# A graph attention layer on one core: the mean of the rows by 32 small matmuls ahead of the first stage instead of a running sum in the middle

## The chip, the core and the metric

The kernel runs on one core of a Trainium2 chip. The metric is the device time of one execution in microseconds; before the change the median of three runs is 197.99 us (197.77 to 198.34). TensorE (PE; its weight loads are PEld) multiplies, VectorE (DVE), ScalarE (ACT) and GpSimd (POOL) work elementwise, SyncE (SP) only issues DMAs. The engines run side by side, each through its own list of instructions in order, and wait for one another on semaphores.

## The reference

```
h = relu(layernorm(x))                     # x is 4096 x 128
H = h @ W_fc + b_fc
s_src = H @ w_att[:128];  s_dst = H @ w_att[128:]
scores = s_src[:, None] + s_dst[None, :] + b_att
scores = where(A > 0, scores, -1e9)        # A is 4096 x 4096, int32
out = x + softmax(scores, axis=1) @ H
```

The softmax over a row does not depend on s_src or b_att, as they add the same to every allowed entry. So the weight of node j is w_j = exp(d_j - max d), with d_j the part of s_dst that comes from h, and row i is the sum of w_j H_j over its neighbours, divided by the sum of w_j over its neighbours. A row without a single neighbour gets the plain mean of H over all nodes; for that case the kernel needs mean(h) and mean(h) @ W_fc.

## The kernel before, in words

**Tiling.** x, its relu and so on lie in SBUF as 32 tiles of 128 nodes (T = 32). The 4096 output columns of the transposed adjacency are cut into 8 blocks of 512, and these into three groups of 4, 3 and 1 blocks (GROUPS), one PSUM bank per block. A unit is one tile of source nodes by one group: 32 units of 1 MB, 32 units of 768 KB, and 8 units that take four tiles of the last block each, 72 in all. SP loads units into a ring of 10 slots and refills a slot once its mask is made (L236 to L240). DVE turns a unit of int32 into a mask of 0 and 1 (L377), in one of 4 mask buffers, and may do so once PE is through with the pair of units that used it.

**Before the first unit.** DVE takes the statistics of x (L432), computes the reciprocal standard deviation `rstd` for all 32 tiles (L443 to L456), and then the dot product of each relu tile with the attention vector (L462, 32 times). ACT makes the relu tiles beside that (L302, one increment of relu_ready each). PE has little to do here: two matmuls for the attention vector (L606, L607), then a transpose of `d_max` (L611) and a matmul with `d_top` (L613) that spread the maximum over all partitions. From that come w_j on ACT (L305), `w_over_std` on DVE (L475), the weighted tiles (L315), and their splitting into a high part and a low part (L391, L320, L394).

**The first and later units.** Per pair of units PE runs, for each tile and block, a matmul with the high part as the stationary operand and the mask as the moving one (L630), one with the low part (L636), and the denominators from the same masks (L652). What stands after each pair is fixed by the loop at the end of PE's list: den_columns (L666) turns the denominators of the group before, and products (L676) multiplies the summed blocks of the group before by W_fc.

**The mean.** In group 1, DVE adds relu * rstd over the 32 tiles into `row_sum`, four tiles per unit in units 0 to 7 of the group (L525 and the line ahead of it), folds the four partial sums, and PE multiplies with a matrix of 1/N (`ps_mean`, L688, after the pair that begins at local 8), DVE copies it, and PE multiplies by W_fc (`ps_mean_H`, L691, local 10). DVE copies that to `mean_H` at local 14. The results of group 0 (result_of, L414 and L422) read it, at local 16 to 22; the products of group 0 stand on PE at local 12 to 18.

Here local is the number of a unit within its group, and n its number among all. On PE `relu_ready`, `v_in_psum` and the like are the names of semaphores. An ordinary fp32 matmul of the program is two LDWEIGHTS and two MATMUL instructions in the trace (L666, one call of which has four matmuls, shows 8 of each); the matmuls of L630 and L636 are one of each.

Of the kernel before, what the change touches and what calls it, by code (L numbers as in the profile page):

```python
# [40 lines left out]
def gnn_kernel(nc, x, adj_0, adj_1, adj_2, adj, w_fc, w_fc_t, b_fc, w_att, a_att, b_att, out):  # L41
# [24 lines left out]
    with ExitStack() as ctx:  # L66
# [15 lines left out]

        row_sum = weighted[:, 0, :].rearrange("p (t d) -> p t d", t=PER)
        ones_over_n = weighted[:, 1, 0:P]
# [65 lines left out]
        ps_mean = bank[:, 7, P:2 * P]  # L150
        ps_mean_H = bank[:, 7, 2 * P:3 * P]
# [20 lines left out]
        relu_ready = sem("relu_ready")  # L172
        d_max_ready = sem("d_max_ready")
# [22 lines left out]
        row_sum_ready = sem("row_sum_ready")  # L196
# [166 lines left out]
        def _(dve):  # L363
# [89 lines left out]
            for i in range(3):  # L453
                link(nc.vector.tensor_tensor(newton[:], rstd[:], rstd[:], ALU.mult))  # L454
                link(nc.vector.tensor_tensor(newton[:], newton[:], minus_half_var[:], ALU.mult))  # L455
                link(nc.vector.scalar_tensor_tensor(out=rstd[:], in0=newton[:], scalar=1.5, in1=rstd[:],  # L456
                                                    op0=ALU.add, op1=ALU.mult))
            dve.wait_ge(v_in_psum, 1)
# [26 lines left out]
            for n in range(MASKS, LAST):  # L485
# [5 lines left out]
                if n == 11:  # L491
                    nc.vector.tensor_reduce(neg_min[:], d_raw[:], AX_X, ALU.min, negate=True).then_inc(neg_min_ready, 1)
                if n == 12:
# [9 lines left out]
                if n in range(14, 14 + CHUNKS):  # L503
                    rows = x_sb[:, (n - 14) * PER:(n - 13) * PER, :]
                    link(nc.vector.tensor_tensor(rows, rows, b_row[:].unsqueeze(1).to_broadcast([P, PER, D]), ALU.add))
                if n == 25:
# [11 lines left out]
                if g == 1:  # L518
                    if local < CHUNKS:
                        for i in range(PER):  # L520
                            t = local * PER + i
                            if local == 0:
                                last = nc.vector.tensor_scalar(row_sum[:, i, :], relu[:, t, :], rstd[:, t:t + 1], None, ALU.mult)
                            else:
                                last = nc.vector.scalar_tensor_tensor(out=row_sum[:, i, :], in0=relu[:, t, :], scalar=rstd[:, t:t + 1],  # L525
                                                                      in1=row_sum[:, i, :], op0=ALU.mult, op1=ALU.add)
                        link(last)
                    if local == CHUNKS:
                        inverse_of(0)
                        nc.vector.memset(ones_over_n, 1.0 / N)  # L530
                        link(nc.vector.tensor_tensor(row_sum[:, 0:2, :], row_sum[:, 0:2, :], row_sum[:, 2:4, :], ALU.add))
                        nc.vector.tensor_tensor(row_sum[:, 0, :], row_sum[:, 0, :], row_sum[:, 1, :], ALU.add).then_inc(row_sum_ready, 1)
                    if local == 12:
                        dve.wait_ge(mean_in_psum, 1)
                        nc.vector.tensor_copy(mean_wide[:], ps_mean).then_inc(mean_wide_ready, 1)
                    if local == 14:
                        dve.wait_ge(mean_H_in_psum, 1)
                        link(nc.vector.tensor_copy(mean_H[:], ps_mean_H))
                    if local in (16, 18, 20, 22):
                        result_of(0, (local - 16) // 2, results_ready)  # L540
# [62 lines left out]
        def _(pe):  # L603
# [3 lines left out]
            nc.tensor.matmul(ps_v[:, D:2 * D], a_wide[:, 1, :], w_T[:], start=True, stop=True).then_inc(v_in_psum, 1)  # L607

# [71 lines left out]
            for n in range(0, LAST, 2):  # L680
# [5 lines left out]
                if g == 1 and local == 8:  # L686
                    pe.wait_ge(row_sum_ready, 1)
# [75 lines left out]
```

## Time and profile before

| | |
|---|---|
| median of three runs | 197.99 us |
| time of the profiled execution | 197.99 us |
| its span, first to last instruction | 196.2 us |
| busy: PE, PEld, DVE, ACT, POOL | 160.4, 111.4, 143.1, 31.8, 3.4 us |
| mean granted TensorE clock over the span | 0.985 |
| DMA | 71.81 MB, mean 366 GB/s |

The span lies within the time of the execution; 1.8 us are outside it. Busy times overlap, as the engines run side by side, and the end of a matmul is modelled, so the starts of following matmuls tell more than the durations. In the page's map of 40 slices of 4.9 us, PE is nearly idle in the first six, and fully busy from the seventh or eighth to the 38th; the DMA engines are full from the second or third slice to the 35th.

### The profile page before, as it was taken

How to read it: one execution, taken by the hardware profiler on the slowest of the kernel's cores; microseconds unless marked ns; L12 is line 12 of the kernel's file. 1: busy time of each engine (PE TensorE's matmuls, PEld its weight loads, DVE VectorE, ACT ScalarE, POOL GpSimd, SP SyncE). 2: the span in 40 equal slices, each digit the busy share in tenths (PEclk: the TensorE clock that was granted, in tenths of full speed). 3: DMA queues.
4: the chain of work that ended last, by engine and by line, in shares of the span. 5: the costliest groups of instructions: out<-in, count | busy, mean ns of one | idle time of the engine just before them, and what ended most of it. 6: DMA issues, size and time to landing. Idle time of an engine off the chain costs nothing.

```text
span 196.2 us, 2471 instructions
## 1 busy us (share of the span) xinstructions
PE 160.4 (82%) x867; PEld 111.4 (57%) x867; DVE 143.1 (73%) x361; ACT 31.8 (16%) x86; POOL 3.4 (2%) x19
## 2 busy tenths in 40 slices
PE   0200017999999999999999999999999999999950
PEld 0100015676776667777675766677775666777740
DVE  1768989599958878585558998568995646569751
ACT  2657009378100000000005000000000003000010
POOL 2000002000000000000000000000000000000000
PEclk9999999999999999999999999999999999999995
DMA  5899999999999999999999999999999999961201
GB/s 172 201 383 428 424 421 426 413 424 424 416 424 416 423 421 421 421 419 420 414 420 417 416 415 415 421 414 418 416 416 422 426 423 424 408 233 59 83 29 55
DMA packets 14414, 71.81 MB, mean 366 GB/s; under 512 B 1856, under 2 KB 2880, under 8 KB 9408
## 3 DMA queue, kind: packets, MB, share of 16 engines
q1 hardware_dynamic: 11952, 69.21, 86.3%
q10 hardware_dynamic: 2448, 2.43, 3.9%
q8 instruction: 7, 0.11, 0.2%
q14 instruction: 7, 0.06, 0.1%
HBM read 69.54 MB, written 2.10 MB: 365 GB/s over the span
## 4 chain that ended last, share of the span: by engine, by line
PE 81%; DVE 9%; DMA 5%; SPq 1%; ACT 1%; issue 1%; DVEq 0%
PE bank L630 34%; PE bank L636 30%; PE bank L652 10%; DMA x_sb<-x 5%; PE bank L676 4%; DVE low L462 4%; PE bank L666 1%; DVE stats L432 1%; SPq L233 1%; DVE x_sb L414 1%; DVE x_sb L422 0%; ACT weighted L315 0%; DVE newton L455 0%; DVE rstd L456 0%; DVE newton L454 0%
## 5 line engine op out<-in xcount | busy, mean ns | idle before, releaser
L377 DVE TENSOR_SCALAR mask<-ring 128x2048 fp32r<-128x2048 int32 (+1 forms) x70 | 76.1, 1102 | 35.4 <-PE bank L652 30.7
L630 PE MATMUL bank<-mask,high 128*128 128x512 f32 x256 | 79.9, 414 | 1.9 <-ACT high L320 1.9
L636 PE MATMUL bank<-mask,low 128*128 128x512 f32 x256 | 75.3, 396 | 0.0
L630 PEld LDWEIGHTS bank<-mask,high 128*128 128x128 f32 x256 | 46.7, 192 | 21.4 <-issue 10.2
L636 PEld LDWEIGHTS bank<-mask,low 128*128 128x128 f32 x256 | 49.0, 192 | 11.1
L333 ACT COPY sums_T<-bank 128x512 f32<-128x512 f32 x8 | 4.2, 597 | 130.5 <-PE bank L636 130.5
L652 PE MATMUL bank<-mask,w_cols 128*32 128x512 bf16 x256 | 22.8, 392 | 0.0
L611 PE MATMUL bank<-ident,d_max 128*1 128x128 f32 x1 | 0.4, 370 | 19.4 <-DVE d_max L466 19.4
L432 DVE BATCH_NORM_STATS2 stats<-x_sb 128x6 f32<-128x128 f32 x32 | 6.8, 280 | 6.7 <-DMA x_sb<-x 6.6
L652 PEld LDWEIGHTS bank<-mask,w_cols 128*32 128x32 bf16 x256 | 4.3, 94 | 12.7 <-issue 12.7
L611 PEld LDWEIGHTS bank<-ident,d_max 128*1 128x1 f32 x1 | 0.1, 79 | 19.7 <-issue 19.7
L315 ACT ACTIVATE weighted<-relu,w_over_std 128x128 f32<-128x128 f32 x32 | 10.4, 393 | 0.8 <-DVE w_over_std L475 0.3
L302 ACT ACTIVATE relu<-x_sb,neg_mean 128x128 f32<-128x128 f32 x32 | 9.6, 391 | 3.7 <-DVEq L438 3.7
L422 DVE SCALAR_TENSOR_TENSOR x_sb<-bank,inv_den,x_sb 128x128 f32<-128x128 f32 x32 | 9.0, 345 | 0.8
L676 PEld LDWEIGHTS bank<-w_sb,sums_T 128*128 128x128 f32 x64 | 7.7, 191 | 3.3 <-issue 2.7
L414 DVE SCALAR_TENSOR_TENSOR x_sb<-mean_H,is_empty,x_sb 128x128 f32<-128x128 f32 x32 | 9.1, 346 | 0.0
L676 PE MATMUL bank<-w_sb,sums_T 128*128 128x128 f32 x64 | 9.0, 286 | 0.1
L525 DVE SCALAR_TENSOR_TENSOR weighted<-relu,rstd,weighted 128x128 f32<-128x128 f32 x28 | 7.9, 344 | 0.0
L462 DVE SCALAR_TENSOR_TENSOR low<-relu,v_rows 128x128 fp32r<-128x128 f32 x32 | 6.9, 284 | 0.0
L606 PE MATMUL bank<-w_T,a_wide 128*128 128x128 f32 x2 | 0.8, 486 | 6.9 <-DVE a_wide L441 6.9
L320 ACT CAST high<-high_bits 128x512 fp32r<-128x512 f32 (+2 forms) x10 | 5.3, 533 | 5.9 <-DVE high_bits L391 5.9
L394 DVE TENSOR_TENSOR low<-weighted,high_bits 128x512 fp32r<-128x512 f32 (+2 forms) x10 | 5.9, 586 | 0.3
(80 smaller groups left out, 46.5 us busy)
## 6 DMA issues: line engine op xcount, KB each, us to landing
ring<-adj SPq DMA_DIRECT2D x39, 1024.0 KB, 16.0
ring<-adj SPq DMA_DIRECT2D x32, 768.0 KB, 15.4
x_sb<-x SPq DMA_DIRECT2D x8, 256.0 KB, 6.4
out<-x_sb ACTq DMA_DIRECT2D x7, 256.0 KB, 6.7
ring<-adj SPq DMA_DIRECT2D x4, 256.0 KB, 19.3
out<-x_sb ACTq DMA_DIRECT2D x4, 64.0 KB, 1.8
a_row<-w_att ACTq DMA_DIRECT2D x1, 128.0 KB, 7.8
w_T<-w_fc_t ACTq DMA_DIRECT2D x1, 64.0 KB, 3.6
```

What stands on the lines that cost most here:

```text
L302: nc.scalar.activation(relu[:, t, :], x_sb[:, t, :], ACT.Relu, bias=neg_mean[:, t:t + 1]).then_inc(relu_ready, 1)
L315: last = nc.scalar.activation(weighted[:, u % 2, at], relu[:, t, :], ACT.Copy, scale=w_over_std[:, t:t + 1])
L377: nc.vector.tensor_scalar(mask[:, n % MASKS, 0:cols], ring[:, n % RING, 0:cols], 0.0, None, ALU.is_gt).then_inc(masks_ready, 1)
L414: nc.vector.scalar_tensor_tensor(out=row, in0=mean_H[:], scalar=is_empty[:, col], in1=row, op0=ALU.mult, op1=ALU.add).then_inc(vector_chai ...
L422: last = nc.vector.scalar_tensor_tensor(out=row, in0=bank[:, OUT_BANK + k % 2, m * D:(m + 1) * D], scalar=inv_den[:, col], in1=row, op0=AL ...
L432: last = nc.vector.bn_stats(stats[:, t, :], x_sb[:, t, :])
L462: last = nc.vector.scalar_tensor_tensor(out=low[:, t, :], in0=relu[:, t, :], scalar=1.0, in1=v_rows[:, 1, :], op0=ALU.mult, op1=ALU.mult, ...
L525: last = nc.vector.scalar_tensor_tensor(out=row_sum[:, i, :], in0=relu[:, t, :], scalar=rstd[:, t:t + 1], in1=row_sum[:, i, :], op0=ALU.mu ...
L630: nc.tensor.matmul(bank[:, b, :], high[:, t, :], mask[:, n % MASKS, cols], start=(t == 0), stop=False)
L636: last = nc.tensor.matmul(bank[:, b, :], low[:, t, :], mask[:, n % MASKS, cols], start=False, stop=(t == T - 1))
L652: last = nc.tensor.matmul(bank[32 * q:32 * q + 32, DEN_BANK, :], w_cols[:, t, :], mask_16[:, n % MASKS, q * BLOCK:(q + 1) * BLOCK, 1], sta ...
L676: last = nc.tensor.matmul(bank[:, OUT_BANK + k % 2, m * D:(m + 1) * D], sums_T[:, b, m * P:(m + 1) * P], w_sb[:], start=True, stop=True)
```

## The change

The mean of relu * rstd over all nodes is no longer summed on DVE. Instead PE runs 32 fp32 matmuls that accumulate in one PSUM column, each with a relu tile (128 x 128) as the stationary operand and that tile's column of rstd (128 x 1) as the moving one. They stand in PE's list between the matmuls for the attention vector and the transpose of d_max, behind a wait on the new semaphore rstd_ready and one wait on relu_ready each. DVE scales and widens the column at unit 11 (group 0), PE multiplies it by W_fc after the pair that begins with unit 14, and DVE copies the product at unit 23. The products of group 0 move from local 12, 14, 16, 18 of group 1 to local 2, 4, 6, 8, and the reading of the denominators and the results of group 0 from local 8 and 16 to 22, to local 4 and 6 to 12. Line numbers in texts and rows are those of the kernel before.

```diff
--- before.py
+++ after.py
@@ -79,9 +79,6 @@
         low = sb("low", [P, T, D], F32R)
         weighted = sb("weighted", [P, 2, PER * D], F32)
         high_bits = sb("high_bits", [P, 2, PER * D], I32)
-
-        row_sum = weighted[:, 0, :].rearrange("p (t d) -> p t d", t=PER)
-        ones_over_n = weighted[:, 1, 0:P]
         sums_T = sb("sums_T", [P, 4, BLOCK], F32)
         den_rows = sb("den_rows", [P, BLOCK], F32)
         w_cols = sb("w_cols", [P, T, 32], BF16)
@@ -147,8 +144,8 @@
         ps_v = bank[:, 5, 0:2 * D]
         ps_d_max = bank[0:1, 6, 0:P]
         ps_minus_D = bank[:, 6, P:P + 1]
-        ps_mean = bank[:, 7, P:2 * P]
-        ps_mean_H = bank[:, 7, 2 * P:3 * P]
+        ps_mean = bank[:, 7, 0:1]
+        ps_mean_H = bank[:, 7, P:2 * P]
         ps_transposed = [bank[:, i, :] for i in range(2)]
         ps_gen_sums = bank[:, 2, 0:P]
         ps_gen = bank[:, 3, 0:D]
@@ -170,6 +167,7 @@
         pool_chain = sem("pool_chain")
         means_ready = sem("means_ready")
         relu_ready = sem("relu_ready")
+        rstd_ready = sem("rstd_ready")
         d_max_ready = sem("d_max_ready")
         d_max_row_ready = sem("d_max_row_ready")
         d_top_ready = sem("d_top_ready")
@@ -193,7 +191,6 @@
         products_done = sem("products_done")
         results_ready = sem("results_ready")
         last_results_ready = sem("last_results_ready")
-        row_sum_ready = sem("row_sum_ready")
         mean_in_psum = sem("mean_in_psum")
         mean_wide_ready = sem("mean_wide_ready")
         mean_H_in_psum = sem("mean_H_in_psum")
@@ -455,6 +452,8 @@
                 link(nc.vector.tensor_tensor(newton[:], newton[:], minus_half_var[:], ALU.mult))
                 link(nc.vector.scalar_tensor_tensor(out=rstd[:], in0=newton[:], scalar=1.5, in1=rstd[:],
                                                     op0=ALU.add, op1=ALU.mult))
+            dve.sem_inc(rstd_ready, 1)
+
             dve.wait_ge(v_in_psum, 1)
             link(nc.vector.tensor_copy(v_rows[:].rearrange("p c d -> p (c d)"), ps_v))
             for t in range(T):
@@ -490,6 +489,9 @@
                     split(n)
                 if n == 11:
                     nc.vector.tensor_reduce(neg_min[:], d_raw[:], AX_X, ALU.min, negate=True).then_inc(neg_min_ready, 1)
+                    dve.wait_ge(mean_in_psum, 1)
+                    nc.vector.tensor_scalar(mean_wide[:], ps_mean.to_broadcast([P, P]), 1.0 / N, None,
+                                            ALU.mult).then_inc(mean_wide_ready, 1)
                 if n == 12:
                     dve.wait_ge(att_landed, 32)
                     dve.wait_ge(b_landed, 16)
@@ -503,6 +505,9 @@
                 if n in range(14, 14 + CHUNKS):
                     rows = x_sb[:, (n - 14) * PER:(n - 13) * PER, :]
                     link(nc.vector.tensor_tensor(rows, rows, b_row[:].unsqueeze(1).to_broadcast([P, PER, D]), ALU.add))
+                if n == 23:
+                    dve.wait_ge(mean_H_in_psum, 1)
+                    link(nc.vector.tensor_copy(mean_H[:], ps_mean_H))
                 if n == 25:
                     dve.wait_ge(neg_min_all_ready, 1)
                     link(nc.vector.tensor_scalar(fits[:, 0:1], neg_min_all[:], minus_D[:], MAX_SPREAD,
@@ -516,28 +521,10 @@
                                                         in1=fits[:, 0:1], op0=ALU.is_ge, op1=ALU.mult))
                     nc.vector.tensor_scalar(flag[:], fits[:, 0:1], 0.0, None, ALU.is_equal).then_inc(path_chosen, 1)
                 if g == 1:
-                    if local < CHUNKS:
-                        for i in range(PER):
-                            t = local * PER + i
-                            if local == 0:
-                                last = nc.vector.tensor_scalar(row_sum[:, i, :], relu[:, t, :], rstd[:, t:t + 1], None, ALU.mult)
-                            else:
-                                last = nc.vector.scalar_tensor_tensor(out=row_sum[:, i, :], in0=relu[:, t, :], scalar=rstd[:, t:t + 1],
-                                                                      in1=row_sum[:, i, :], op0=ALU.mult, op1=ALU.add)
-                        link(last)
-                    if local == CHUNKS:
+                    if local == 4:
                         inverse_of(0)
-                        nc.vector.memset(ones_over_n, 1.0 / N)
-                        link(nc.vector.tensor_tensor(row_sum[:, 0:2, :], row_sum[:, 0:2, :], row_sum[:, 2:4, :], ALU.add))
-                        nc.vector.tensor_tensor(row_sum[:, 0, :], row_sum[:, 0, :], row_sum[:, 1, :], ALU.add).then_inc(row_sum_ready, 1)
-                    if local == 12:
-                        dve.wait_ge(mean_in_psum, 1)
-                        nc.vector.tensor_copy(mean_wide[:], ps_mean).then_inc(mean_wide_ready, 1)
-                    if local == 14:
-                        dve.wait_ge(mean_H_in_psum, 1)
-                        link(nc.vector.tensor_copy(mean_H[:], ps_mean_H))
-                    if local in (16, 18, 20, 22):
-                        result_of(0, (local - 16) // 2, results_ready)
+                    if local in (6, 8, 10, 12):
+                        result_of(0, (local - 6) // 2, results_ready)
                 if g == 2:
                     if local == 4:
                         inverse_of(1)
@@ -606,6 +593,12 @@
             nc.tensor.matmul(ps_v[:, 0:D], a_wide[:, 0, :], w_T[:], start=True, stop=True)
             nc.tensor.matmul(ps_v[:, D:2 * D], a_wide[:, 1, :], w_T[:], start=True, stop=True).then_inc(v_in_psum, 1)
 
+            pe.wait_ge(rstd_ready, 1)
+            for t in range(T):
+                pe.wait_ge(relu_ready, t + 1)
+                last = nc.tensor.matmul(ps_mean, relu[:, t, :], rstd[:, t:t + 1], start=(t == 0), stop=(t == T - 1))
+            last.then_inc(mean_in_psum, 1)
+
             pe.wait_ge(constants_ready, 1)
             pe.wait_ge(d_max_ready, 1)
             nc.tensor.transpose(ps_d_max, d_max[:], ident[:]).then_inc(d_max_row_ready, 1)
@@ -683,18 +676,15 @@
                 sums(n + 1)
                 denominators(n)
                 local = n - FIRST[g]
-                if g == 1 and local == 8:
-                    pe.wait_ge(row_sum_ready, 1)
-                    nc.tensor.matmul(ps_mean, row_sum[:, 0, :], ones_over_n, start=True, stop=True).then_inc(mean_in_psum, 1)
-                if g == 1 and local == 10:
+                if n == 14:
+                    pe.wait_ge(w_landed, 16)
                     pe.wait_ge(mean_wide_ready, 1)
                     nc.tensor.matmul(ps_mean_H, mean_wide[:], w_sb[:], start=True, stop=True).then_inc(mean_H_in_psum, 1)
                 if g == 1:
                     if local == 0:
-                        pe.wait_ge(w_landed, 16)
                         den_columns(0)
-                    if local in (12, 14, 16, 18):
-                        products(0, (local - 12) // 2)
+                    if local in (2, 4, 6, 8):
+                        products(0, (local - 2) // 2)
                 if g == 2:
                     if local == 0:
                         den_columns(1)
```

## Rows read from the trace of the kernel before

**Rows 1.** The page, chain that ended last: share of the span by line

```profile
PE bank L630 34%; PE bank L636 30%; PE bank L652 10%; DMA x_sb<-x 5%; PE bank L676 4%; DVE low L462 4%; PE bank L666 1%; DVE stats L432 1%; SPq L233 1%; DVE x_sb L414 1%; DVE x_sb L422 0%; ACT weighted L315 0%; DVE newton L455 0%; DVE rstd L456 0%; DVE newton L454 0%
```

**Rows 2.** The waits, who waited for whom: us in total, times, longest

```profile
PE bank L611 <- DVE d_max L466: 19.4, 1, 19.4
...
DVE mask L377 <- DMA ring<-adj: 4.3, 4, 1.3
...
PE bank L630 <- ACT high L320: 1.9, 1, 1.9
```

**Rows 3.** Windows: us, PE, PEld, DVE, ACT, POOL busy, granted clock, DMA share, GB/s

```profile
60.00:100.00 40.00, 40.00 (x221) 27.54 (x218) 27.61 (x33) 0.00 (x0) 0.00 (x0) 1.00 1.01 420
175.00:180.00 5.00, 5.00 (x37) 4.10 (x37) 4.17 (x13) 0.00 (x0) 0.00 (x0) 1.00 0.05 20
190.40:190.60 0.20, 0.00 (x0) 0.00 (x0) 0.20 (x2) 0.00 (x0) 0.00 (x0) 0.74 0.00 0
```

**Rows 4.** Timeline ahead of the first unit, several engines: start us, us, engine, line

```profile
14.88 3.32 ACT L302 ACTIVATE relu<-x_sb,neg_mean 128x128 f32<-128x128 f32 x11
...
19.37 0.19 DVE L456 SCALAR_TENSOR_TENSOR rstd<-newton,rstd 128x32 f32<-128x32 f32 x1
...
20.06 0.29 DVE L462 SCALAR_TENSOR_TENSOR low<-relu,v_rows 128x128 fp32r<-128x128 f32 x1
...
27.21 0.19 DVE L466 TENSOR_REDUCE d_max<-d_raw 128x1 f32<-128x32 f32 x1
...
27.54 0.37 PE L611 MATMUL bank<-ident,d_max 128*1 128x128 f32 x1 [19.44 <-DVE d_max L466]
...
28.28 0.58 PE L613 MATMUL bank<-d_top,minus_ones 1*128 1x1 f32 x2 [0.37 <-DVE d_top L469]
...
29.67 0.69 ACT L315 ACTIVATE weighted<-relu,w_over_std 128x128 f32<-128x128 f32 x2 [0.26 <-DVE w_over_std L475]
...
30.81 2.04 PE L630 MATMUL bank<-mask,high 128*128 128x512 f32 x4 [1.95 <-ACT high L320]
```

**Rows 5.** Timeline near the end, denominators of the last block, 128x1 moving

```profile
188.21 0.95 PE L666 MATMUL bank<-ones_col,den_rows 128*128 128x1 f32 x8
```

**Rows 6.** By source line: count, duration ns min/median/max, first and last start us

```profile
L666 PEld LDWEIGHTS bank<-ones_col,den_rows x8: 192/192/192, 188.1 to 188.9; 128*128 128x128 f32 x8
L666 PE MATMUL bank<-ones_col,den_rows x8: 169/250/250, 188.2 to 188.9; 128*128 128x1 f32 x8
...
L607 PEld LDWEIGHTS bank<-w_T,a_wide x2: 333/336/338, 7.3 to 7.5; 128*128 128x128 f32 x2
L607 PE MATMUL bank<-w_T,a_wide x2: 421/422/422, 7.5 to 7.7; 128*128 128x128 f32 x2
...
L613 PEld LDWEIGHTS bank<-d_top,minus_ones x2: 283/306/328, 28.3 to 28.4; 1*128 1x128 f32 x2
L613 PE MATMUL bank<-d_top,minus_ones x2: 347/358/368, 28.3 to 28.5; 1*128 1x1 f32 x2
...
L611 PEld LDWEIGHTS bank<-ident,d_max x1: 79/79/79, 27.5 to 27.5; 128*1 128x1 f32 x1
```

**Rows 7.** Chain that ended last, in order of time: start us, us, what

```profile
32.85 1.71 PE bank L636 x4
34.56 1.71 PE bank L630 x4
36.27 1.28 PE bank L636 x4
37.55 0.57 PE bank L652 x8
...
39.24 0.92 PE bank L636 x4
...
119.41 0.91 PE bank L630 x3
...
122.95 0.42 PE bank L688 x2
123.37 0.70 PE bank L630 x3
```

**Rows 8.** The page, costliest groups: busy us, mean ns, idle before it

```profile
L525 DVE SCALAR_TENSOR_TENSOR weighted<-relu,rstd,weighted 128x128 f32<-128x128 f32 x28 | 7.9, 344 | 0.0
```

## The prediction

> **What bounds the kernel now.** I read the chain of waits first. About four fifths of the span lies on PE, on the two matmul lines of the units (L630, L636), the denominators (L652) and the products (L676); DVE has a share only through what stands ahead of the first unit [rows 1]. Then the waits: once the units run, PE waits for nobody; its long waits are 19.4 us for d_max, ahead of everything, and 1.9 us for the first high part [rows 2]. The windows say the same: in 60 to 100 us PE is busy 40.00 of 40.00 us, DVE 27.61, and in 175 to 180 us PE is still full while the DMA engines have nearly nothing left (20 GB/s) [rows 3]. So from 30.81 us, when the first unit's matmul starts, PE's own list decides, and what DVE or the DMA queues save there is worth nothing. DMA is close behind: DVE waited 4.3 us for adjacency in four places [rows 2], with 420 GB/s moving all through the middle [rows 3]. A later start of PE gives that more room, an earlier one takes it away.
>
> Ahead of 30.81 us the order is a single chain, which I read in the timeline [rows 4]: rstd is done at 19.37 + 0.19 = 19.56 us, DVE makes 32 dot products from 20.06, d_max is done at 27.21 + 0.19 = 27.40, PE transposes it at 27.54, the matmul with d_top follows at 28.28, then w_j, the weighted tile at 29.67, and the first unit at 30.81. The transpose is the step to watch, as the new matmuls stand in front of it in PE's list. A shift of the transpose by x shifts the first unit by x, and with it everything to the end.
>
> **The change part by part.**
>
> *DVE's sum goes.* 28 instructions of 344 ns go (7.9 us busy) [rows 8], with four more of that line's kind and two folds. They lie beside a PE that is fully busy and waits for no mask. Worth: 0.
>
> *The two mean matmuls of the middle.* L688 takes 0.42 us on PE's chain, but the next L630 then takes 0.70 where, after denominators alone, it takes 0.91 [rows 7]; the short matmuls fill a gap that is there without them. Net 0.42 - 0.21 = 0.21 us saved. L691 stays on the path, only in another place: 0. Sum: -0.2 us.
>
> *Products, denominators and results of group 0 earlier.* The same instructions in the same order, ten locals earlier; DVE's results stand four locals behind the products as before, when PE never had to wait for them. Every extra wait they carry is for something done a pair or more ago. DVE has up to 1.4 us more work in those units and 1.4 us less from the sum. The output transfers go earlier, beside 420 GB/s of input; PE has the depth of the ring as cover. I take 0, bounds -0.3 and +0.5 us (a wait of a few tenths at one transition, like the longest of the DMA waits, 1.3 us, shared over DVE's lead of up to four masks).
>
> *A semaphore increment and two small DVE steps.* The increment stands in DVE's chain, but the stream behind it ends later than DVE's chain (below), so it is covered; the copies at units 11 and 23 lie beside PE. 0; without the cover some 0.1 us.
>
> *The 32 new matmuls.* All relu tiles are there at 14.88 + 3.32 = 18.20 us [rows 4], so only rstd holds the stream: from 19.56 us plus the 0.14 us that lay between d_max and PE's transpose, 19.7. Up to the transpose there are 27.5 - 19.7 = 7.8 us of cover. What is needed is 64 LDWEIGHTS of 128 columns and 64 MATMULs of one column, as L666, fp32 with 128x1 moving, has 8 of each for four matmuls [rows 5, 6]. There the eight take 0.95 us, the last of them 0.25, so seven steps in 0.70: 0.10 us each. At that pace: 64 * 0.10 = 6.4 us, under the cover, and the change would be free.
>
> But that is a warm PE. At 19.7 us PE has done nothing since L607, 11 us ago. Its records of that time show half pace: the first unit's matmuls take 1.71 us for four, 427 ns each for 512 columns, which is 1.2 GHz, and from about 36.9 us on 0.92 us for four, 228 ns, the 2.4 GHz level [rows 7]. Weight loads are slow there too: 192 ns warm, 283 to 338 ns at L607 and L613, of which only 79 ns are not columns (L611 loads one column) [rows 6]. So 128 columns cost some 204 ns at the low level. The same shape as the new ones, a load of 128 columns and one column moving, is L613 at low pace: it starts at 28.28, both halves are over at 28.86, and the last lasts 0.35 to 0.37, so the second started 0.21 to 0.23 us behind the first [rows 4, 6]; L607 with its two starts at 7.5 and 7.7 agrees. I take 0.215 us, twice the warm value. Sum: 64 * 0.215 = 13.8 us. The stream ends at 19.7 + 13.8 = 33.5 us, and the transpose stands there instead of at 27.5: +6.0 us. Bounds of this term: 64 * 0.10 = 6.4 us (no delay at all), and, if each of the 32 waits on relu_ready keeps the next load from being drawn ahead, 32 times the whole of L613, 0.58 us: 18.6 us, +10.8. I stay at 0.215, as both low-pace rows give it, and since a wait that is already fulfilled has 0.43 us per matmul to hide behind.
>
> The Trainium skill, "TensorE: Matmul & The Clock Gate", section "LDWEIGHTS (loading the stationary operand)", prices a load by its columns over 1.2 GHz. By that it would be an estimated 107 ns for 128 columns, 6.8 us for 64, hence no delay, and 197.8 us; the low-pace loads of L607 and L613 speak against it, the warm ones don't.
>
> *What is late next.* With the stream in front, DVE has d_max six microseconds before PE can take it, then the chain from transpose to first unit runs as before (3.3 us). PE comes to it at low pace again, so the slow first four groups of matmuls are paid as before. The ring is full by then, and SP's refills start later; the units behind need 2.2 us each of PE against 2.5 us of DMA (1.05 MB at 420 GB/s), so the ring's lead of ten has to last, and it did with less at the end.
>
> **Sum.** Against the profiled execution (197.99 us, span 196.2, which is also the median): +6.0 - 0.2 = 203.8 us, 2.9% slower.
>
> **The rivals.**
>
> *A: the stream brings PE to its full clock, and it stays.* For: before, PE rose about 6.1 us after the first unit began (30.81 to 36.9) while it worked without a pause, and the new stream too is without a pause. Then 6.1 us at 0.215 are 28 steps, the other 36 take 3.6 us, and the stream ends at 29.4: +1.9. In return the first units run at full pace: their first four groups took 2.04 + 1.71 + 1.71 + 1.28 = 6.74 us instead of 4 * 0.92 = 3.68, so -3.1. With -0.2: 196.6 us, faster. It decides from the point where the rise comes less than 8.8 us into the stream (41 slow steps and 23 fast end at 30.8, where delay and gain are even). Against: PE moves one column per load of 128, far from what it did before the rise of the units; there are 3.3 us with three instructions between stream and first unit; and at the end the clock had already fallen at 190.5, 1.3 us after the last matmul at 189.16 [rows 3, 5]. The Trainium skill, "TensorE: Matmul & The Clock Gate", Part 1, says that a busy PE releases its throttle and an idle one gets it back; by that rule this rival would be the forecast, if such a stream counts as busy, which no row here shows.
>
> *B: it rises in the stream and falls again ahead of the first unit.* +1.9 - 0.2: 199.7 us. The fall at the end speaks for it.
>
> *C: the load is not bound by PE's clock.* Steps of 0.10 at the low level too: the stream is over at 26.1 and hidden, 197.8 us, no change. The second start at L613, 0.21 behind the first, speaks against it.
>
> *D: waits between the matmuls cost.* Between 0.215 and 0.29 us a step: up to 208.6 us. In the trace of before no PE wait in such a row of short matmuls is seen.
>
> **How the numbers follow.** Forecast 0.65, D 0.08, B 0.10, A 0.10, C 0.07. The forecast's own range is 202.5 to 205.3 (0.20 to 0.23 a step: 12.8 to 14.7 us, and some tenths for the middle and the place at which the clock rises in the first unit). The range reaches down to B and up into D: 199.5 to 207.0; outside are A, C and half of D. What can be told from no change is 0.3%, 0.6 us. Faster is A, 0.10; within 0.3% is C, 0.07; slower is the rest, 0.83.
>
> **What would show it.** In the profile of the changed kernel: 64 MATMULs and 64 loads from 19.7 us, 0.21 to 0.22 us from start to start, the transpose right behind the last at about 33.5, and DVE idle for some six microseconds ahead of d_top, with PE now the releaser of the longer wait; the first unit at about 36.8, its groups of four at 1.71 again; PE without idle time from there; the last matmul about six microseconds later. Steps of 0.10 would make C true or, if they come only after slow ones, A or B, and then the first unit's pace (0.92 or 1.71 us for four) tells A from B. A gap in PE in group 1 would show that the moved products are not free. If the transpose starts within a microsecond of 27.5, the forecast is wrong at its main term.

## The result and the profile after

| | before | changed |
|---|---|---|
| median of the timed runs | 197.88 us (4 runs, 197.64 to 198.34) | 203.25 us (4 runs, 202.75 to 203.72) |
| ratio, 95% interval | | 1.0257 (1.0221 to 1.0294) |
| profiled execution, its span | 197.99, 196.2 us | 202.71, 200.9 us |
| busy: PE, DVE | 160.4, 143.1 us | 172.9, 133.7 us |

The changed kernel is 2.6% slower; 203.8 us was forecast. DVE has 9.4 us less work and PE 12.5 us more. Lines of the changed kernel are other ones: the stream is L599, the transpose of d_max L604, the matmul with d_top L606, a unit's matmuls L623 and L629, its denominators L645.

The timeline ahead of the first unit answers to [rows 4] (start us, us, engine, line):

```profile
19.36 0.19 DVE L453 SCALAR_TENSOR_TENSOR rstd<-newton,rstd 128x32 f32<-128x32 f32 x1
19.66 13.73 PEld L599 LDWEIGHTS bank<-rstd,relu 128*128 128x128 f32 x64 [11.62 <-DVEq L455]
19.66 13.82 PE L599 MATMUL bank<-rstd,relu 128*128 128x1 f32 x64 [11.32 <-DVEq L455]
...
27.31 0.19 DVE L465 TENSOR_REDUCE d_max<-d_raw 128x1 f32<-128x32 f32 x1
...
33.34 0.37 PE L604 MATMUL bank<-ident,d_max 128*1 128x128 f32 x1
33.75 0.28 DVE L468 TENSOR_REDUCE d_top<-bank 1x1 f32<-1x128 f32 x1 [5.92 <-PE bank L604]
...
36.62 2.04 PE L623 MATMUL bank<-mask,high 128*128 128x512 f32 x4 [1.95 <-ACT high L317]
```

PE begins the stream at 19.66 us and comes to the transpose at 33.34: 64 steps in 13.7 us, 0.214 us each. DVE had d_max at 27.50 and then waits 5.92 us for PE. The transpose is 5.80 us later than before (27.54), the first unit 5.81 us (30.81).

From there on PE's chain answers to [rows 7] (start us, us, what):

```profile
36.62 2.04 PE bank L623 x4
38.66 1.58 PE bank L629 x4
40.24 0.92 PE bank L623 x4
41.16 0.91 PE bank L629 x4
...
73.70 0.42 PE bank L682 x2
74.12 0.93 PE bank L623 x4
...
109.41 0.91 PE bank L623 x3
```

Here the slow groups are two, not four: 2.04 + 1.58 + 0.92 + 0.91 = 5.45 us where before there were 6.74. The clock rose 3.3 us into the first unit instead of 6.1. So the lag behind the kernel before is 5.81 us at the first unit and 4.5 at its first denominators (42.06 against 37.55). Group 1 begins at 109.41 against 104.37, 5.0 us later; of the half microsecond that the kernel lost again there, 0.2 is the mean matmul L682, which now stands in group 0. The rest are pairs of units that took 4.42 to 4.46 us from start to start where before all took 4.42; no run here says why. Group 1 itself is 0.45 us shorter, as two such matmuls left it, and the span ends 4.7 us later.

The gaps that the forecast feared elsewhere are not there. In the waits, no matmul waits for a mask, and the four waits of DVE for adjacency [rows 2] are gone, as they are with 24 matmuls in the stream, while with one or with 16 there are six: the later start gave DMA its room. The 43.2 us below are DVE standing behind a busy PE, 30.7 before (the waits: us in total, times, longest):

```profile
DVE mask L374 <- PE bank L645: 43.2, 31, 2.6
...
DVE d_top L468 <- PE bank L604: 5.9, 1, 5.9
```

### The profile page after: what moved, and what is told of

Its sections match the earlier page's. It is cut to its first block, busy times and chain, and to the rows that moved or that the text cites. A ratio compares the mean times of both kernels' runs of the same rounds, so it can differ in the third digit from the quotient of the medians.

```text
span 200.9 us, 2561 instructions
## 1 busy us (share of the span) xinstructions
PE 172.9 (86%) x929; PEld 124.0 (62%) x929; DVE 133.7 (67%) x326; ACT 31.7 (16%) x86; POOL 3.4 (2%) x19
## 4 chain that ended last, share of the span: by engine, by line
PE 85%; DVE 5%; DMA 4%; SPq 1%; ACT 1%; issue 1%; DVEq 0%
PE bank L623 33%; PE bank L629 30%; PE bank L645 10%; PE bank L599 7%; DMA x_sb<-x 4%; PE bank L669 4%; PE bank L659 1%; DVE stats L429 1%; SPq L230 1%; DVE x_sb L411 1%; DVE x_sb L419 0%; ACT weighted L312 0%; DVE rstd L453 0%; DVE newton L452 0%; DVE newton L451 0%
## 5 line engine op out<-in xcount | busy, mean ns | idle before, releaser
L374 DVE TENSOR_SCALAR mask<-ring 128x2048 fp32r<-128x2048 int32 (+1 forms) x70 | 75.5, 1102 | 43.5 <-PE bank L645 43.2
L623 PE MATMUL bank<-mask,high 128*128 128x512 f32 x256 | 79.2, 411 | 2.0 <-ACT high L317 2.0
L629 PE MATMUL bank<-mask,low 128*128 128x512 f32 x256 | 74.9, 394 | 0.0
L623 PEld LDWEIGHTS bank<-mask,high 128*128 128x128 f32 x256 | 46.2, 190 | 22.0 <-issue 10.7
L629 PEld LDWEIGHTS bank<-mask,low 128*128 128x128 f32 x256 | 48.6, 190 | 10.9
L599 PE MATMUL bank<-rstd,relu 128*128 128x1 f32 x64 | 13.8, 352 | 11.3 <-DVEq L455 11.3
L645 PE MATMUL bank<-mask,w_cols 128*32 128x512 bf16 x256 | 22.9, 394 | 0.0
L599 PEld LDWEIGHTS bank<-rstd,relu 128*128 128x128 f32 x64 | 13.7, 333 | 11.6 <-DVEq L455 11.6
L645 PEld LDWEIGHTS bank<-mask,w_cols 128*32 128x32 bf16 x256 | 4.3, 95 | 12.7 <-issue 12.7
L507 DVE TENSOR_TENSOR x_sb<-x_sb,b_row 128x512 f32<-128x512 f32 x8 | 5.5, 685 | 0.0
```

The lines of the kernel that those rows point to most:

```text
L374: nc.vector.tensor_scalar(mask[:, n % MASKS, 0:cols], ring[:, n % RING, 0:cols], 0.0, None, ALU.is_gt).then_inc(masks_ready, 1)
L599: last = nc.tensor.matmul(ps_mean, relu[:, t, :], rstd[:, t:t + 1], start=(t == 0), stop=(t == T - 1))
L623: nc.tensor.matmul(bank[:, b, :], high[:, t, :], mask[:, n % MASKS, cols], start=(t == 0), stop=False)
L629: last = nc.tensor.matmul(bank[:, b, :], low[:, t, :], mask[:, n % MASKS, cols], start=False, stop=(t == T - 1))
L645: last = nc.tensor.matmul(bank[32 * q:32 * q + 32, DEN_BANK, :], w_cols[:, t, :], mask_16[:, n % MASKS, q * BLOCK:(q + 1) * BLOCK, 1], sta ...
```

## The experiments

Each run is compared with runs of the kernel before on the same chip; their median was 197.2 to 197.4 us.

### How many of the matmuls the cover holds

The rest of the change alone, with one mean matmul left in the stream:

```diff
-            for t in range(T):
+            for t in range(1):          # stop at t == 0
                 pe.wait_ge(relu_ready, t + 1)
                 last = nc.tensor.matmul(ps_mean, relu[:, t, :], rstd[:, t:t + 1], ...)
```

> The changed kernel with only the first of the 32 mean matmuls (left out: the other 31, so that the mean read for rows without neighbours is wrong; everything else of the change stays). Theory S (the whole slowdown is the stream of 64 load and multiply steps at PE's low clock, 0.214 us each, that outlasts its 7.8 us of cover): transpose back at about 27.5 us, time 0.2 us under the kernel before, 197.7. Rival M (part of it comes from the moved products, results and output transfers, or from the new waits on DVE): still above the kernel before by that part, 1 us or more.

Measured: 197.43 us, ratio 1.0004 (0.9981 to 1.0028). The transpose is back at 27.22. So moved products, earlier output transfers, new waits and DVE's shorter work are together worth nothing that can be measured, and rival M is out. The 0.2 us of gain lie inside the interval and are neither shown nor denied by the time.

With 16 (the edit is `range(16)`):

> The changed kernel with the first 16 of the 32 mean matmuls (the other 16 left out, so the mean is wrong). Theory S: 16 * 0.428 = 6.9 us of stream from 19.7 us, over at 26.5, inside the cover, so the same as with one: 197.7. Rival P (the stream costs in proportion, 5.4 us for 32, through something other than being late for the transpose, such as SBUF reads beside DVE's dot products or lost time later): half of it, about 200.5, and DVE's 32 dot products longer than 6.9 us.

Measured: 197.39 us, ratio 0.9997 (0.9975 to 1.002). The stream and the transpose, in the timeline:

```profile
19.92 6.99 PE L599 MATMUL bank<-rstd,relu 128*128 128x1 f32 x32 [11.73 <-DVEq L455]
27.89 0.37 PE L604 MATMUL bank<-ident,d_max 128*1 128x128 f32 x1 [0.98 <-DVE d_max L465]
```

It is over at 26.91, and PE then waits 0.98 us for d_max. Half of the work costs nothing. DVE's dot products beside the stream took 283 ns each (284 before, 289 in the changed kernel): the two engines read the same relu tiles without a price worth naming.

With 24 (`range(24)`):

> The changed kernel with the first 24 of the 32 mean matmuls (the last 8 left out, so the mean is wrong). Theory S: 24 * 0.428 = 10.3 us from about 19.5, transpose about 2.3 us late, time 2.1 us over the kernel before: beyond 18 matmuls each one costs 0.43 us. Rival P (in proportion to the number, or a step once the stream is there at all): with none of the cost seen at 16, a straight line from 16 to 32 gives half of 5.4 us, 2.7 us; a step gives all or nothing.

Measured: 200.09 us, two runs, ratio 1.0136 (1.0086 to 1.0187), +2.7 us.

```profile
19.45 10.40 PE L599 MATMUL bank<-rstd,relu 128*128 128x1 f32 x48 [11.34 <-DVEq L455]
29.71 0.37 PE L604 MATMUL bank<-ident,d_max 128*1 128x128 f32 x1
```

The trace gives 0.214 us a step again and a transpose at 29.71. The time alone does not tell the theory (+2.1, and 0.43 us for each further matmul) from the straight line of rival P (+2.7 of 5.4): it fell on the rival's value, with an interval of 1 us to either side. The starts in the trace tell them apart, together with the free 16. From 24 to 32 the transpose moves by 3.63 us (29.71 to 33.34); the stream itself began 0.21 us later, which leaves 0.43 us for each of the 8 matmuls.

### The same stream where PE is warm

```diff
-            (stream ahead of the transpose)
+                if n == 4:
+                    pe.wait_ge(rstd_ready, 1)
+                    (the same 32 matmuls)
                 if n == 14:
```

> The same 32 mean matmuls, as in the change, but placed after the pair of units 4 and 5, where PE runs at its full clock and waits for nobody. Theory S with a step bound by PE's clock: 64 * 0.10 to 0.107 = 6.4 to 6.8 us, less the 0.2 us gap behind the denominators, all on the path: 204.0 to 204.3, with transpose at 27.5. Rival W (0.214 us a step whatever the clock): 13.7 us, 211.3. DVE may fill its four masks meanwhile and wait.

Measured: 209.7 us, ratio 1.0629 (1.0583 to 1.0674). Neither 204 nor 211. The windows show why (us, PE, PEld, DVE, ACT, POOL busy, granted clock, DMA share, GB/s):

```profile
45.00:46.00 1.00, 1.00 (x13) 0.99 (x9) 1.00 (x2) 0.89 (x4) 0.00 (x0) 1.00 1.04 434
47.00:48.00 1.00, 1.00 (x7) 1.00 (x6) 1.00 (x2) 0.42 (x1) 0.00 (x0) 0.51 1.01 410
52.00:55.00 3.00, 3.00 (x16) 3.00 (x16) 0.00 (x0) 0.00 (x0) 0.00 (x0) 0.50 1.02 423
60.00:61.00 1.00, 1.00 (x4) 0.81 (x3) 0.00 (x0) 0.00 (x0) 0.00 (x0) 0.67 0.93 385
```

The stream starts at 45.01 at full clock, nine to ten loads a microsecond, 0.112 us a step. Two microseconds in, with PE busy all the while, the granted clock falls to 0.50, the 1.2 GHz level, and five loads a microsecond remain. It stays down through the stream, which lasts 11.9 us, and up to 60.7, when units have run again for 3.8 us; their first pair took 1.7 us more than usual. So neither expected time came: the step does follow PE's clock, as the theory had it, but this stream doesn't keep the clock up.

### PE kept at work ahead of the stream

```diff
+            def warm(count):
+                for _ in range(count):
+                    nc.tensor.matmul(bank[:, 0, :], warm_src[:, 0:P], warm_src[:, 0:BLOCK], start=True, stop=True)
+            ...                             # wait until warm_src is filled
+            for t in range(T):
+                pe.wait_ge(relu_ready, t + 1)
+                warm(1)
+            warm(6)
             pe.wait_ge(rstd_ready, 1)
```

`warm_src` is a part of the tile of high parts that is written much later, filled with fp32 ones and read as bf16.

> The changed kernel, and ahead of the stream PE is kept at work with matmuls whose product nobody reads (bf16 ones, 128x512 moving): one behind each relu tile and 6 more. Nothing is left out. Theory H (a stream that moves one column per load does not hold the full clock, as in the middle, where it fell 2.0 us into the stream): the stream begins at 0.107 us a step and goes on at 0.214 after 1 to 3.5 us; it ends at 30 to 32.5, time 2.5 to 5 us over the kernel before, and the first units are slow. Rival K (in the middle something else made it fall; a warm PE keeps its clock through 7 us of back-to-back work): 64 * 0.107 = 6.9 us, over at 26.5, inside the cover, 197.2 or less.

Measured: 198.65 us, ratio 1.0074 (1.0036 to 1.0112), 1.3 us over the kernel before and less than the 2.5 us that theory H wanted. In its windows the stream runs at ten loads a microsecond to 25.2 us, and slowly after that:

```profile
22.00:23.00 1.00, 1.00 (x11) 1.00 (x10) 1.00 (x11) 0.00 (x0) 0.00 (x0) 1.00 0.99 418
25.00:26.00 1.00, 1.00 (x7) 1.00 (x8) 1.00 (x11) 0.00 (x0) 0.00 (x0) 0.60 1.00 418
26.00:28.00 2.00, 2.00 (x11) 2.00 (x11) 1.86 (x15) 0.00 (x0) 0.00 (x0) 0.50 1.03 418
```

The clock held 5.3 us into the stream, not 1 to 3.5, so the transpose came at 28.58, about one microsecond late, and the first unit ran slowly. Rival K is out: the fall came here too, in a stream without a gap. So theory H had the mechanism right and the time at which the clock falls wrong. Most of the 5.4 us of the change's price is back, by nothing but a warm PE ahead of it.

### The operands swapped

```diff
-                last = nc.tensor.matmul(ps_mean, relu[:, t, :], rstd[:, t:t + 1], ...)
+                last = nc.tensor.matmul(ps_mean_row, rstd[:, t:t + 1], relu[:, t, :], ...)
```

The mean comes out as a row of 128; DVE scales it at unit 11, one more small matmul spreads it, and W_fc follows at unit 18.

> All 32 mean matmuls at the same place, with the operands swapped: rstd's column (128x1) is loaded, the relu tile (128x128) moves, the mean comes out as a row and is spread by one more small matmul in group 0 (complete computation). Theory S, with the step bound by the 128 fp32 columns loaded at the low clock: a step of one loaded column and 128 moving ones takes 0.11 to 0.13 us (L611 and L606 bound it), 64 of them 7 to 8.5 us, so the transpose is at 27.5 to 28.2 and the time 197.7 to 198.5. If in addition moving columns are what brings the clock up, the first units run fast: 195 to 196.5. Rival W (a step costs 0.214 us whatever is loaded, through the waits or the issue of four instructions): unchanged, 203.3.

Measured: 197.2 us, ratio 0.9979 (0.9944 to 1.0013): the price of the change is gone. But not for the reason that I gave. The ten executions lie between 196.26 and 199.68 us, and the profiled one, 198.43, is among the three longest. The timeline of PE:

```profile
19.18 10.03 PE L605 MATMUL bank<-relu,rstd 128*1 128x128 f32 x64 [11.13 <-DVEq L459]
29.14 0.27 PE L610 MATMUL bank<-ident,d_max 128*1 128x128 f32 x1
```

Two windows of the stream's line alone (us, PE, PEld busy with counts, clock, DMA share, GB/s):

```profile
22.20:23.20 1.00, 1.00 (x7) 0.56 (x6) 1.00 1.02 426
26.20:27.20 1.00, 1.00 (x12) 0.76 (x10) 1.00 1.02 426
```

Up to 25 us there are five to six loads a microsecond, from then on ten. (The clock column reads 1.00 in both although the pace doubles: ahead of the first change that a trace holds it reads so in every window, and the pace of the instructions tells the level.) So a slow step is no cheaper than before: with one column loaded and 128 moving, it is again about 0.21 us, not 0.11 to 0.13. What helped is that this stream brought the clock up 5.9 us after it began, which the stream of the change did not do in 13.7 us. It is over at 29.2, 1.6 us late by the transpose; in this execution the clock fell again at about 31.9, in the gap ahead of the first unit.

### Warm up to the first unit

The swapped stream, filling matmuls ahead of it as above, and 7 more behind the matmul with d_top:

```diff
             nc.tensor.matmul(ps_minus_D, minus_ones[:], d_top[:], start=True, stop=True).then_inc(D_in_psum, 1)
+            warm(7)
```

> The swapped stream (rstd loaded, relu moving), with the same filling matmuls ahead of it and 7 more between the matmul with d_top and the first unit. Complete computation. Theory H: 128 moving columns hold the clock; the stream takes 64 * 0.107 = 6.9 us and is over before d_max; the first units start at 2.4 GHz and take 3.7 us instead of 6.7, so about 3 us under the kernel before: 194.0 to 195. Rival G (DMA takes the gain: DVE already waited 4 to 6 us for adjacency near the end, and PE then waits for masks there): PE idle in the last two groups, 195.5 to 197.

And the kernel before, with nothing but filling (the same, `warm(42)` in place of `warm(6)` and the stream):

> The kernel before, with filling matmuls only: one behind each relu tile, 42 more up to the transpose, and 7 between the matmul with d_top and the first unit. Nothing else is changed. Theory H: transpose at 27.5 or a few tenths later, first units at full clock, 3 us less: 194.3 to 195.5. Rival G: as in the run with the swapped stream, PE waits for masks near the end and keeps 1 to 3 us of it. If this equals the swapped and warmed kernel, the mean's new form is worth nothing and the clock is worth all.

Measured: 197.04 us (0.9964, 0.994 to 0.9989) and 196.79 us (0.9971, 0.9945 to 0.9997). PE of the second:

```profile
16.77 10.33 PE L613 MATMUL bank<-high 128*128 128x512 bf16 x46
26.97 0.27 PE L623 MATMUL bank<-ident,d_max 128*1 128x128 f32 x1
27.61 0.38 PE L625 MATMUL bank<-d_top,minus_ones 1*128 1x1 f32 x2 [0.37 <-DVE d_top L471]
27.92 1.69 PE L613 MATMUL bank<-high 128*128 128x512 bf16 x7
29.93 1.17 PE L643 MATMUL bank<-mask,high 128*128 128x512 f32 x4 [0.33 <-ACT high L322]
30.94 1.08 PE L649 MATMUL bank<-mask,low 128*128 128x512 f32 x4
```

The early units do run at full clock (from start to start 1.0 and 0.9 us for four, where before it was 1.8 and 1.7). Yet of 3 us only 0.5 or less arrive in the median, about 0.3%: theory H's 194.0 to 195.5 us is missed, and both times lie at the upper end of rival G. Between the two kernels the time shows no difference, so the mean's new form is worth nothing that can be told, and what was gained belongs to the clock.

The 3 us were also too much to ask of a median. They are taken from the one profiled execution of before, 197.99 us long, in which the clock rose 6.1 us into the first unit. In the eight other traces without filling behind d_top it rose after 3.0 to 5.6 us; at 1.71 us for four against 0.92 that is worth 1.4 to 2.6 us (an estimate). And the profiled executions of the two warmed kernels, 196.15 and 196.04 us, are shorter than their medians, so what their traces show is an execution that gained more.

The swap with the 7 behind d_top only, and nothing ahead of the stream:

> The swapped stream without filling matmuls ahead of it, only the 7 between the matmul with d_top and the first unit. Complete computation. Theory H: the stream begins slow and rises inside (it took 10.0 us with the swap alone), the transpose is 1 to 2 us late, the 7 keep the clock up, the first units take 3.7 us; net 1 to 2 us under the swap alone before DMA has its say, 196 to 197. Rival J (the filling is too short, or comes when the clock has already fallen): first units slow, 197 to 198.5, and the 7 matmuls at half pace delay the first unit by 1 us.

Measured: 196.93 us (0.9974, 0.9949 to 0.9998). The stream took 9.3 us, with ten loads a microsecond from 4.5 us after its start, the transpose stood at 28.45, about a microsecond late, and the first unit was fast. That is within the swap alone's interval, so the gain over it that I forecast is not shown.

### Where the gain of the warm start went

Rival G put it down to DMA. In the trace of the warmed kernel before, DVE waits for adjacency 12 times, 12.0 us in all (4 times, 4.3 us in [rows 2]), and the first theory was about DVE's order: behind its last full mask stand the results of blocks 4 and 5, and only then the last four quarter masks.

```diff
                         result_of(1, 0, results_ready)
-                        result_of(1, 1, results_ready)
 ...
+            result_of(1, 1, results_ready)      # behind the last four masks
             result_of(1, 2, results_ready)
```

> The swapped and warmed kernel, with the second of group 1's results moved on DVE from ahead of the last four masks to behind them. Complete computation. Theory L (with the early units at full clock the end is set by the last adjacency and then by DVE's own order: five microseconds of results stand between the last full mask and the last four quarter masks, while PE runs out of work): the quarter masks are ready 2.3 us earlier, PE's gap near the end shrinks by 1 to 1.5 us, time 1 to 2 us under the same kernel without it: 195 to 196. Rival N (the last transfers of adjacency alone set the end): the quarter masks are no sooner usable, same as before, 197.0.

> The kernel before, with only the second of group 1's results moved behind the last four masks. Theory L: PE never waits for those masks in the kernel before (it is busy in 175 to 180 us and its chain runs through), so 0 to 0.5 us: 197.3. Rival: the last masks or the last results are on its path already: 1 us or more either way.

Measured: 196.65 us (0.9972, 0.9944 to 0.9999), and 197.63 us (1.0012, 0.9987 to 1.0036) for the same edit in the kernel before. Theory L falls: the quarter masks were ready 2.3 us sooner (they start at 178.29, at 180.62 in the swapped and warmed kernel without the edit), and the end did not move. The traces say what the end hangs on. In the warmed kernel before, PE's last multiplication of a unit starts at 182.85 and its successors are through by 183.8, but ACT copies the sums only at 184.66, released by DVE:

```profile
182.85 0.39 PE L649 MATMUL bank<-mask,low 128*128 128x512 f32 x1
183.17 0.64 PE L665 MATMUL bank<-mask,w_cols 128*32 128x512 bf16 x8
184.66 0.58 ACT L335 COPY sums_T<-bank 128x512 f32<-128x512 f32 x1 [21.20 <-DVE x_sb L424]
```

In ACT's list the copy stands behind the wait for the last result of group 1, only because that result's output transfer is issued there. In the profiled execution of the kernel before PE was so late (the last multiplication at 186.15, the copy at 186.58, released by PE) that this order cost nothing. So:

```diff
-                    for k in range(b0 - GROUPS[g - 1][1], b0):
+                    for k in range(b0 - GROUPS[g - 1][1], b0 if g < LAST_GROUP else b0 - 1):
                         act.wait_ge(results_ready, k + 1)
                         ...                 # output transfer of block k
 ...
+            act.wait_ge(results_ready, BLOCKS - 1)
+            ...                             # output transfer of block 6, behind the copy of the sums
```

> The swapped and warmed kernel (results on DVE in their old order), with ACT's copy of the last block's sums put ahead of its wait for the last result of group 1 and that result's output transfer. Complete computation. Theory Q (what keeps 1 to 1.5 us of the gain is ACT's list: in the warmed kernels the last multiplication is over at 183.2 to 183.7 us, but the copy starts at 184.7, when DVE's results are through): the copy starts right behind the last multiplication, the end comes 1.0 to 1.5 us sooner, 195.4 to 196.1 beside 197.3 for the kernel before. Rival D2 (the last adjacency and DVE's masks and results set the end): the copy is earlier and the last denominators are not, 196.7 to 197.

Measured: 195.70 us (six runs), ratio 0.9917 (0.989 to 0.9943) beside 197.16: theory Q holds, and this version is 0.8% faster than the kernel before.

```profile
183.88 0.39 PE L652 MATMUL bank<-mask,low 128*128 128x512 f32 x1
...
184.31 0.59 ACT L336 COPY sums_T<-bank 128x512 f32<-128x512 f32 x1 [19.90 <-PE bank L652]
...
186.97 0.16 DVE L409 COPY den<-bank 128x4 f32<-128x4 f32 x1 [1.15 <-PE bank L682]
```

The copy is released by PE again and follows the last multiplication by 0.4 us, where it was 1.7 us in the swapped and warmed kernel without the edit (183.14 to 184.79). From the first unit (30.71) to the copy are 153.6 us, 154.6 and 154.7 in the two warmed kernels. By the ratios (0.9964 and 0.9917, each beside the kernel before on its own chip) the edit is worth about 0.9 us. It was not run alone in the kernel before, without the swap and the filling.

Rival G is not out by this. DVE waited for adjacency 13.5 us in this execution, more than in any other, and the chain that ended last goes back through it (start us, us, what):

```profile
153.83 21.97 DMA ring<-adj
...
175.82 1.23 DVE mask L384
...
178.21 1.14 DVE x_sb L429 x4
...
179.48 1.13 PE bank L692 x8
```

The last full unit of adjacency lands, DVE makes its mask and the result of one block, and PE, idle for 0.16 us, takes up the next products, for which that result had to make room. The landing hardly follows PE. These are the last full mask in the kernel before and in the same kernel warmed (start us, us, engine, line):

```profile
175.72 1.23 DVE L377 TENSOR_SCALAR mask<-ring 128x2048 fp32r<-128x2048 int32 x1 [1.20 <-DMA ring<-adj]
...
174.80 1.23 DVE L379 TENSOR_SCALAR mask<-ring 128x2048 fp32r<-128x2048 int32 x1 [1.22 <-DMA ring<-adj]
```

PE's last multiplication comes 3.3 us sooner in the second (182.85 for 186.15), this mask only 0.9. So in the warmed kernels DVE's results were late because adjacency was, and ACT's order carried that to the end. PE did not wait for masks, as rival G had it, but the transfers did take a part of the gain, and they are on the chain of the fastest version still. How much faster adjacency would have to come was not tried.

## Why the prediction came out as it did, step by step

*The bound.* PE from the first unit to the end, with everything ahead of it a chain through the transpose: held. The transpose moved by 5.80 us and the first unit by 5.81.

*The stream's term.* 0.215 us a step by the two rows at low pace [rows 6], 0.214 measured; 13.8 us forecast, 13.7 measured; cover 7.8 us, and 16 matmuls fit into it for nothing. The choice that decided was to take the price of a small matmul from a row at the same clock rather than from the many warm ones [rows 5], which would have made the change free. The warm value itself was read low, 0.10 for 0.112 us: I divided the 0.70 us between the first and the last start of [rows 5] by seven, but the first two starts are only 0.03 us apart. At 0.112 the 64 take 7.1 us and would still fit (an estimate).

*Why it costs that.* I had laid it to the 128 loaded columns. For this stream the trace cannot tell. The swap, with one column loaded and 128 moving at the same 0.21 us, shows that the loaded columns are not needed for such a step: 128 fp32 columns of either operand took it. That part of the reasoning gave the right number from the right row and would have missed a swapped stream.

*DVE's sum, the products, the results, the output transfers at 0:* held, 1.0004 with a single mean matmul left. *The two mean matmuls, -0.2 us:* one that left group 1 for group 0 cost there what it gave (L682, 0.42 less 0.20), and group 1 got shorter by 0.45 us for the two. At these two places the sum of -0.2 fits; over the whole of PE's work it does not show beside the pairs of group 0 that took a few hundredths longer, and it is below what the time can tell.

*"The slow first four groups of matmuls are paid as before."* This step missed. They were 1.3 us cheaper in the profiled execution, as the clock rose 3.3 us after the first unit instead of 6.1. This time varies whatever the kernel: 5.0 us with one mean matmul, 3.5 with 16, 5.6 with 24, and 3.5 in the kernel before with DVE's last results moved. The 1.3 us cover the difference between the 5.8 us of the forecast and the 4.7 of the two spans. Whether it also makes the measured 5.4 (203.25 - 197.88) is not shown; the interval, 4.4 to 5.8 us, holds the forecast.

*The rivals.* A (the stream raises the clock and it stays) and B (it raises it and loses it again) would have needed a rise within 13.7 us of unbroken work; none came. What I held against A, one column moving for each load, was the right thing to look at: put into a warm PE, the same stream lost the clock 2.0 and 5.3 us after it began. The Trainium skill, "TensorE: Matmul & The Clock Gate", Part 1, says that a busy PE releases its throttle and an idle one gets it back. Here the profile has PE busy throughout such a stream, and the clock didn't rise in one case and fell in two, so for a stream of this kind the measurement decides against reading "busy" off the profile. With 128 columns moving the clock rose 5.9 and 4.5 us after the stream began, and there the trace agrees with the rule. C (steps of 0.10 us at the low level) is out by the starts. D (a price for the waits between) is out: 0.214 is the step with a wait in every second one. The Trainium skill, "TensorE: Matmul & The Clock Gate", section "LDWEIGHTS (loading the stationary operand)", prices a load by its columns over 1.2 GHz, an estimated 0.107 us for 128. The warm step of load and matmul, 0.112 us, is near that; the low-level step, 0.214 us, is twice it.

## What to carry to other kernels

A small fp32 matmul in an idle stretch of PE has to be priced at the clock that PE has there: here 0.43 us instead of 0.22. By the warm price the 32 would have fitted into the 7.8 us of cover (an estimate); by the price they had, 16 fitted and 32 cost 5.4 us. If a side computation goes ahead of a step on the critical path in an engine's own list, count how many fit into the wait that is there, and put the rest elsewhere. And when a speedup at the front doesn't come out at the end, look in the lists of the idle engines for a wait that used to end early enough not to matter: here ACT's wait for a result ahead of a copy, worth about a microsecond after the warm start. Then follow that wait back: here it ended at the landing of adjacency, which an earlier PE hardly brings forward.

## What the runs showed of the hardware that I had not expected

- A stream of fp32 matmuls with a 128x128 stationary and one moving column did not raise the clock in 13.7 us without a gap (PE busy 13.70 of 13.70 us), and in a warm PE the clock fell while it ran, 2.0 us and 5.3 us after its start. The same matmuls with the operands swapped raised it 5.9 us after they began, in another run 4.5 us.
- At the 1.2 GHz level the step was 0.21 us whether 128 columns were loaded and one moved or one loaded and 128 moved; at 2.4 GHz it was 0.112 us for the first and 0.109 for the second (64 in 7.15 us).
- That PE and DVE read the same 32 tiles at the same time hardly showed in either one's pace: DVE's dot products took 284 ns without the stream and 283 to 289 with it, PE's step was 0.214 us beside them and after them.
